# Adjacency row sums of two graphs from a ones column of the last product, in a fused four-layer graph network on eight cores

## The chip, the cores and the metric

The kernel runs on all 8 cores of one Trainium2 chip. Each core takes 4 of the 32 graphs and works through the whole network for them; the cores exchange nothing. The time is that of the slowest core, in device microseconds. One execution also has a profile, with the span of each core (from its first to its last instruction). The engines are TensorE (PE, matmuls; its weight loads are listed as PEld), VectorE (DVE), ScalarE (ACT), GpSimd (POOL) and SyncE (SP, which issues all the DMAs).

## The reference, cut to what matters

x and adj are 32 x 256 x 256. Four layers, each followed by x = layernorm(x + layer(x)):

```
L0:  q, k, v = x Wq^T + bq, x Wk^T + bk, x Wv^T + bv
     w = adj * exp(q k^T);  w = w / rowsum(w);  out = w v
L1:  a = adj * exp(leaky_relu(sj + si + ab));  t = a / (rowsum(a) + 1e-12)
     H = X Wk[0] + bk[0] + (t X) Wk[1] + bk[1] + (t t X) Wk[2] + bk[2];  out = relu(H)
L2:  hypergraph convolution with H = (adj != 0), relu, layer norm, the same convolution again, + x
L3:  deg = rowsum(adj);  agg = (adj x) / max(deg, 1e-6)
     out = relu([x, agg] W^T)
```

The change is in L3: in deg, and in how agg and the relu are computed for some of the graphs. L3 is reordered as relu(x Wa + (adj (x Wb)) / deg): the "own" part ya = x Wa and the "neighbours" part ag = adj yb with yb = x Wb.

## The kernel before, in words

A 256 x 256 matrix of a graph is a tile of 128 partitions x 2 x 256. Every product is made in a reduced-precision format with both factors split in a high and a low part: three matmuls (high x high, high x low, low x high) stand for one. So each operand of a product goes through two steps: name_hi (a rounding copy, on ACT) and name_lo (the difference, on DVE or POOL). On PE, high_terms (line 1009) issues the first two thirds of a product and low_terms (line 1016) the rest, with a wait for the low part between them. A product of two 256 x 256 matrices is 12 matmuls, 8 of high terms and 4 of low terms.

Each engine runs a list of steps, "step:graphs", written out by hand as a string (PE_ORDER, ACT_ORDER, DVE_ORDER, POOL_ORDER, lines 38 to 72); walk (line 74) calls them in that order, so the order of the strings is the order of the engine's queue. Steps wait for one another by semaphores. An engine executes in order: what stands behind a waiting step waits too. SP's order is that of the code at lines 250 to 292.

The steps of which the prediction speaks, with their engine:

- Head: fold_score and fold_biases (PE) make the combined score weights from the first two loads. layer1_aw (DVE, line 688) forms three tiny products from the loaded columns, and the last of them (line 695) completes the two dot products that fold_consts (PE, line 1054) spreads over the partitions; consts (DVE, line 682) takes the result out of PSUM, and v_hi (ACT, line 477) needs it for its bias. xT_lo (POOL, line 349) are the low parts of the four inputs.
- L0 of a graph: t, v, sT (PE: scores), eT (ACT: exp), pT (POOL: times adj), pT_hi (ACT), pT_lo (POOL, line 363), pv (PE, line 1151), z0 and stats0 (DVE), norm0 (POOL), x1 (ACT). xb (POOL) adds the bias of v to x. The value tile val has a column of ones at index D = 256 (memset at line 311, zero in the low part), so pv yields the row sums of w as its column 256, next to the product.
- L1: x1T, y2, siT, y10, z1, z2 (PE); scol, y0, w1, h1 (DVE); zs, e1, T_hi, y1 (ACT); T, T_lo (POOL). z1 uses the same ones column. Beside it HT, binv, gram, G_lo, dinv, drow prepare L2.
- L2: uT, h, y, u2 (PE); sq, r, r_hi, yf_hi (ACT); u, sqs, r_lo, hstat, yf, z3 (DVE); r_lo, yf_lo (POOL).
- L3: x3 (ACT: normalise), x3T (PE: 4 transposes), yb (PE, line 1302), yb_hi (ACT), yb_lo (DVE), ya (PE, line 1346), ag (PE, line 1354; ag_end for the second half of graph 3), z4 (DVE, last_layer at line 952: ends the layer and makes its statistics), norm4 (POOL), outp (ACT; DVE for the last tile), then the store.

SCALED = 2 parts the graphs in two kinds. For graphs 2 and 3, arow and aN scale the adjacency by 1/deg beforehand, so that ag is added onto ya in the same PSUM bank. For graphs 0 and 1 the adjacency stays as it is: ya lies in bank 0 and is copied out by own (ACT, line 613), ag lies in bank 1, and z4 scales it by 1/deg, adds, and applies the relu. For all four graphs deg is made so: SP loads adj a second time, untransposed, into the tile of xT (line 275, after all the other loads but W3T), adj_sum (ACT, line 524) sums its rows by two copies with an accumulator, and adeg (DVE, line 946) makes the maximum with 1e-6 and the reciprocal. zs overwrites the tile, so it waits for adeg.

ps[g] is the PSUM tile of graph g, 2 banks of 512 columns. weighted(g) are columns 0 to 257 of each bank; halves(g, b) are the two halves of bank b.

## Time and profile before

| | |
|---|---|
| median of the timed runs | 135.32 us (135.3 to 135.55, 3 runs) |
| profiled execution | 136.68 us |
| its span on the slowest core (0) | 133.9 us, so 2.78 us around it |
| spans of the eight cores | 132.4 to 133.9 us |
| PE, DVE, ACT, POOL busy on core 0 | 125.4 (94%), 109.4 (82%), 94.3 (70%), 95.6 us (71%) |
| DMA | 9.49 MB in all; the loads fill the first 30 us, the four second loads of adj are 256 KB each |

A row of the timeline gives the start, the busy time, the engine, the line of the kernel, what is written and read, the count of merged instructions, and in brackets the idle time of the engine before it with what ended it. A line can be that of a helper: 1013 is high_terms, 1020 low_terms, 1001 a whole product, 316 and 768 the low parts on POOL and DVE. Times on one core are from that core's first instruction.

### The profile page before, as it was taken

What the parts mean: (1) busy time and instruction counts of PE and PEld (TensorE: products, weight loads), DVE (VectorE), ACT (ScalarE), POOL (GpSimd) and SP (SyncE); (2) the same over time, 40 slices, a digit from 0 to 9 for tenths busy, and PEclk for the clock granted to TensorE, in tenths of its full rate; (3) what the DMA queues carried; (4) which work ended last, traced back from release to release, by engine and by line L of the source; (5) the groups of instructions that cost most, each with busy time, mean ns of one, the idle gap of its engine ahead of it and who ended that gap; (6) DMA issues with size and microseconds to landing.
All of it is one profiled execution on the core that took longest, in us unless ns stands there. A gap on an engine that the chain in (4) does not pass through costs nothing.

```text
span 133.8 us, 2827 instructions; the slowest of 8 cores (132.4 to 133.9 us)
## 1 busy us (share of the span) xinstructions
PE 125.4 (94%) x964; PEld 120.8 (90%) x964; DVE 109.8 (82%) x357; ACT 94.1 (70%) x200; POOL 95.5 (71%) x121
## 2 busy tenths in 40 slices
PE   6999799998989999999999999999999999999950
PEld 6998799997988799889989999899999999999940
DVE  0066988999989999998598879999779699987991
ACT  3056499999969998978828469896786308769450
POOL 4038277179999693599887999999998677645241
PEclk9999999999999999999999999999999999999996
DMA  4899999920000400000000000000000000000224
GB/s 124 196 295 302 347 288 366 312 96 0 5 2 0 157 5 0 0 2 0 5 0 0 0 0 5 0 2 0 0 5 0 0 2 5 0 0 0 78 78 157
DMA packets 5341, 9.49 MB, mean 71 GB/s; under 512 B 720, under 2 KB 2128, under 8 KB 5328
## 3 DMA queue, kind: packets, MB, share of 16 engines
q1 hardware_dynamic: 5328, 9.32, 22.2%
q8 instruction: 7, 0.11, 0.3%
q14 instruction: 6, 0.05, 0.1%
HBM read 8.27 MB, written 1.05 MB: 70 GB/s over the span
## 4 chain that ended last, share of the span: by engine, by line
PE 73%; DVE 13%; DMA 5%; issue 3%; SPq 2%; POOL 2%; POOLq 0%; DVEq 0%
PE ps L1013 30%; PE ps L1020 17%; PE ps L1001 13%; DMA cols<-in_cols 5%; PE ps L1316 3%; PE ps L1177 3%; SPq L241 1%; PE ps L1165 1%; PE ps L1170 1%; DVE sm L754 1%; POOL edge L316 1%; DVE dots L693 1%; SPq L244 1%; DVE sm L764 1%; DVE dots L695 1%
## 5 line engine op out<-in xcount | busy, mean ns | idle before, releaser
L322 POOL TENSOR_TENSOR sm<-sm,minus_half 128x2 f32<-128x2 f32 (+1 forms) x16 | 12.7, 794 | 8.0 <-DVE sm L765 7.6
L316 POOL TENSOR_TENSOR feat<-rest,feat 128x512 fp32r<-128x512 f32 x12 | 15.9, 1332 | 1.8 <-ACT feat L438 1.7
L438 ACT ACTIVATE feat<-rest 128x512 fp32r<-128x512 f32 x12 | 7.4, 628 | 5.6 <-DVE rest L922 4.3
L1001 PE MATMUL ps<-wk_hi,feat 128*128 128x512 f32 x32 | 10.6, 398 | 0.0
L316 POOL TENSOR_TENSOR feat<-wide,feat 128x512 fp32r<-128x512 f32 x4 | 5.1, 1282 | 7.0 <-ACT feat L438 7.0
L768 DVE TENSOR_TENSOR val<-ps,val 128x512 fp32r<-128x512 f32 x12 | 8.2, 684 | 2.0 <-ACT val L438 1.8
L361 POOL TENSOR_TENSOR bufa<-bufa,adjT 128x512 f32<-128x512 f32 x4 | 5.2, 1295 | 6.0 <-ACT bufa L494 6.0
L1013 PE MATMUL ps<-feat,edge 128*128 128x256 f32 x64 | 9.4, 289 | 0.0
L1013 PE MATMUL ps<-val,edge 128*128 128x258 f32 x64 | 9.3, 287 | 0.0
L438 ACT ACTIVATE val<-ps 128x512 fp32r<-128x512 f32 x12 | 7.2, 604 | 2.5 <-PE ps L1020 2.5
L1013 PEld LDWEIGHTS ps<-val,edge 128*128 128x128 f32 x64 | 8.2, 189 | 0.1
L1013 PEld LDWEIGHTS ps<-feat,edge 128*128 128x128 f32 x64 | 8.2, 189 | 0.1
L1013 PE MATMUL ps<-w_hi,edge 128*128 128x258 f32 x32 | 8.1, 291 | 0.0
L586 ACT ACTIVATE wide<-ps,cols 128x256 f32<-128x256 f32 x16 | 6.3, 472 | 2.5 <-PE ps L1020 2.5
L369 POOL TENSOR_TENSOR wide<-wide,adjT 128x512 f32<-128x512 f32 x4 | 5.2, 1291 | 3.9 <-ACT wide L556 3.9
L1013 PE MATMUL ps<-w_lo,edge 128*128 128x258 f32 x32 | 7.9, 282 | 0.0
L1013 PE MATMUL ps<-feat,w_hi 128*128 128x256 f32 x32 | 7.8, 284 | 0.0
L316 POOL TENSOR_TENSOR edge<-adjT,edge 128x512 fp32r<-128x512 f32 x4 | 5.6, 1409 | 2.8 <-ACT edge L438 2.8
L1013 PE MATMUL ps<-feat,w_lo 128*128 128x256 f32 x32 | 7.6, 278 | 0.0
L438 ACT ACTIVATE edge<-wide 128x512 fp32r<-128x512 f32 (+1 forms) x8 | 6.7, 842 | 0.9 <-POOL wide L369 0.9
L1001 PEld LDWEIGHTS ps<-wk_hi,feat 128*128 128x128 f32 x32 | 6.0, 189 | 1.5
L438 ACT ACTIVATE feat<-wide 128x512 fp32r<-128x512 f32 x4 | 2.4, 629 | 6.1 <-DMA wide<-in_xT 6.1
(229 smaller groups left out, 489.2 us busy)
## 6 DMA issues: line engine op xcount, KB each, us to landing
wide<-in_xT SPq DMA_DIRECT2D x4, 256.0 KB, 7.2
adjT<-in_adjT SPq DMA_DIRECT2D x4, 256.0 KB, 7.6
wide<-in_x SPq DMA_DIRECT2D x4, 256.0 KB, 10.0
wide<-in_adj SPq DMA_DIRECT2D x4, 256.0 KB, 12.2
out_x<-bufa SPq DMA_DIRECT2D x8, 128.0 KB, 1.9
rest<-in_aVT_Wk SPq DMA_DIRECT2D x1, 512.0 KB, 8.4
rest<-in_Wk SPq DMA_DIRECT2D x1, 512.0 KB, 10.5
st_w<-in_W1T SPq DMA_DIRECT2D x1, 512.0 KB, 10.6
```

The lines of the kernel that those rows point to most:

```text
L316: pool.tensor_tensor(lo, full, hi.bitcast(F32), ALU.subtract).then_inc(s[done], 1)
L322: pool.tensor_tensor(rstd[g][:, ts], veps[g][:, ts], minus_half[:, ts], ALU.pow).then_inc(s["rs"], 1)
L361: pool.tensor_tensor(E0[g], E0[g], adjT[g][:, :, :], ALU.mult).then_inc(s["pT"], 1)
L369: pool.tensor_tensor(E1[g], E1[g], adjT[g][:, :, :], ALU.mult).then_inc(s["T"], 1)
L438: act.activation(hi, full, ACT.Copy).then_inc(s[done], 1)
L586: last = act.activation(R2[g][:, k, :], hidden(g, k), ACT.Relu, bias=b1_col[:, k:k + 1])
L768: dve.tensor_tensor(lo, full, hi.bitcast(F32), ALU.subtract).then_inc(s[done], 1)
L1001: last = pe.matmul(out, lhs(k, a), rhs(k, b), start=(k == 0 and m == 0), stop=(k == kt - 1 and m == 2))
L1013: pe.matmul(out, lhs(i, k, a), rhs(i, k, b), start=(i % per_bank == 0 and k == 0 and m == 0), stop=False)
L1020: last = pe.matmul(out, lhs(i, k, a), rhs(i, k, b), start=False, stop=((i + 1) % per_bank == 0 and k == kt - 1))
L1177: last = pe.transpose(bank(g, 0)[:, d, tl(j)], X[:, j, tl(d)], ident[:, :])
L1316: last = pe.matmul(out, feat[g][:, a, k, tl(j)], w3[b][:, k, :], start=(n == 0 and k == 0 and m == 0), stop=(alone and n == len(outs) - 1 ...
```

## The change

- ag of graphs 0 and 1 multiplies adj with 258 columns of val instead of 256, so that the row sums of adj appear beside the product. Its output no longer goes into bank 1 but into columns 0 to 257 of both banks, over ya, so it waits for own, which copies ya out.
- z4 of graphs 0 and 1 takes the maximum with 1e-6 and the reciprocal of that column itself. It no longer waits for own (ag did).
- The second loads of adj of graphs 0 and 1, adj_sum:0 and :1, adeg:0 and :1, and the wait of zs:0 and :1 for adeg are gone. Graphs 2 and 3 keep theirs.
- z4 of graph 2 applies relu and addition in one instruction over both halves instead of one for each half. Graph 3 keeps its two.
- All four orders are written anew.

```diff
--- before.py
+++ after.py
@@ -36,39 +36,39 @@
 FILL = 4
 SCALED = 2
 PE_ORDER = """
-    warm_up:0 fold_score:0 fold_biases:0 fill:0 t:0 v:01 fold_consts:0 sT:0 v:23 t:12 pv:0 sT:1 t:3 gram:0
-    fold_layer1:0 sT:2 pv:1 drow:0 sT:3 gram:1 x1T:0 pv:2 y2:0 siT:0 gram:2 drow:1 pv:3 y10:0 drow:2 x1T:1 gram:3
-    z1:0 x1T:2 y2:12 siT:1 drow:3 z2:0 siT:2 x1T:3 spread_layer2:0 y10:12 z1:1 y2:3 z1:2 siT:3 z2:1 uT:0 y10:3 z2:2
-    arow:2 z1:3 uT:1 h:0 arow:3 z2:3 h:1 uT:2 y:0 h:2 uT:3 y:1 h:3 u2:0 y:23 x3T:0 u2:1 yb:0 u2:2 ya:0 u2:3 x3T:1
-    ag:0 x3T:2 yb:1 ya:1 x3T:3 yb:2 ag:1 ya:2 yb:3 ag:2 ya:3 ag:3 ag_end:0
+    warm_up:0 fold_score:0 fold_biases:0 fill:0 t:0 v:0 fold_consts:0 v:1 sT:0 v:2 t:1 v:3 pv:0 t:2 sT:1
+    fold_layer1:0 gram:0 t:3 sT:2 pv:1 drow:0 sT:3 x1T:0 gram:1 y2:0 pv:2 siT:0 pv:3 gram:2 drow:1 y10:0 x1T:1
+    gram:3 drow:2 z1:0 x1T:2 y2:12 siT:1 drow:3 z2:0 siT:2 x1T:3 y10:12 z1:1 y2:3 z1:2 siT:3 z2:1 arow:2
+    spread_layer2:0 y10:3 uT:0 z2:2 z1:3 uT:1 h:0 arow:3 z2:3 h:1 uT:2 y:0 h:2 uT:3 y:1 h:3 u2:0 y:23 x3T:0 u2:1
+    yb:0 u2:2 ya:0 u2:3 x3T:1 ag:0 yb:1 x3T:2 ya:1 x3T:3 yb:2 ag:1 ya:2 yb:3 ag:2 ya:3 ag:3 ag_end:0
 """
 ACT_ORDER = """
-    xT_hi:0 score_hi:0 value_hi:0 xT_hi:1 t_hi:0 xT_hi:23 v_hi:01 eT:0 HTb:0 v_hi:23 pT_hi:0 t_hi:1 HTb:1 t_hi:2
-    layer1_hi:0 eT:1 HTb:2 pT_hi:1 G_hi:0 t_hi:3 eT:2 adj_sum:0 x1:0 drow:0 pT_hi:2 layer2_w1_hi:0 eT:3 x1T_hi:0
-    adj_sum:1 G_hi:1 pT_hi:3 zs:0 y2_hi:0 x1:1 G_hi:2 e1:0 HTb:3 drow:1 y1:0 T_hi:0 x1T_hi:1 drow:2 x1:2 adj_sum:2
-    x1T_hi:2 G_hi:3 w1_hi:0 x1:3 drow:3 zs:1 y2_hi:1 e1:1 zs:2 y2_hi:2 x1T_hi:3 e1:2 adj_sum:3 T_hi:1 y1:1 T_hi:2
-    layer3_hi:0 y1:2 layer2_w2_hi:0 x2:0 w1_hi:1 x2_hi:0 zs:3 y2_hi:3 e1:3 w1_hi:2 T_hi:3 y1:3 x2:1 x2_hi:1 arow:2
-    u_hi:0 w1_hi:3 u_hi:1 r:0 x2:2 arow:3 x2_hi:2 sq:0 r_hi:0 x2:3 u_hi:2 r:1 aT_hi:0 x2_hi:3 sq:1 r_hi:1 r:2 u_hi:3
-    yf_hi:0 sq:2 r_hi:2 r:3 yf_hi:1 r_hi:3 sq:3 x3:0 x3T_hi:0 yf_hi:23 yb_hi:0 x3:1 aT_hi:1 x3:2 x3T_hi:1 own:0 x3:3
-    x3T_hi:2 aT_hi:2 yb_hi:12 aT_hi:3 x3T_hi:3 own:1 outp:0 yb_hi:3 outp:123
+    xT_hi:0 score_hi:0 value_hi:0 xT_hi:1 t_hi:0 xT_hi:23 v_hi:01 eT:0 HTb:0 pT_hi:0 t_hi:1 v_hi:2 layer1_hi:0
+    v_hi:3 HTb:1 t_hi:2 eT:1 HTb:2 G_hi:0 pT_hi:1 t_hi:3 adj_sum:2 eT:2 x1:0 drow:0 eT:3 x1T_hi:0 layer2_w1_hi:0
+    pT_hi:2 G_hi:1 x1:1 pT_hi:3 zs:0 y2_hi:0 adj_sum:3 G_hi:2 e1:0 HTb:3 drow:1 y1:0 T_hi:0 x1T_hi:1 x1:2 drow:2
+    G_hi:3 x1T_hi:2 w1_hi:0 layer3_hi:0 x1:3 zs:1 y2_hi:1 drow:3 e1:1 zs:2 y2_hi:2 x1T_hi:3 T_hi:1 y1:1 e1:2 T_hi:2
+    y1:2 x2:0 w1_hi:1 x2_hi:0 zs:3 y2_hi:3 arow:2 e1:3 w1_hi:2 T_hi:3 y1:3 x2:1 x2_hi:1 layer2_w2_hi:0 u_hi:0
+    w1_hi:3 u_hi:1 r:0 x2:2 x2_hi:2 sq:0 r_hi:0 r:1 r_hi:1 u_hi:2 x2:3 x2_hi:3 arow:3 aT_hi:0 sq:1 r:2 r_hi:2 u_hi:3
+    aT_hi:1 yf_hi:0 sq:2 r:3 sq:3 r_hi:3 yf_hi:1 x3:0 x3T_hi:0 yf_hi:23 yb_hi:0 aT_hi:2 x3:1 own:0 x3T_hi:1 x3:2
+    yb_hi:1 x3:3 x3T_hi:23 own:1 aT_hi:3 yb_hi:23 outp:0123
 """
 DVE_ORDER = """
-    start:0 score_col:0 score_cols:0 score_lo:0 bias_product:0 value_lo:0 layer1_aw:0 t_lo:0 consts:0 HT:0 binv:0
-    v_lo:0 HT:1 v_lo:1 HT:2 v_lo:2 binv:1 v_lo:3 HT:3 t_lo:1 z0:0 layer1_bias:0 binv:2 t_lo:2 stats0:0 layer1_lo:0
-    layer1_folded:0 dinv:0 G_lo:0 t_lo:3 z0:1 stats0:1 binv:3 adeg:0 x1T_lo:0 z0:2 scol:0 G_lo:1 dinv:1 adeg:1
-    y2_lo:0 stats0:2 dinv:2 z0:3 G_lo:2 layer2_gamma:0 y0:0 stats0:3 x1T_lo:1 w1:0 x1T_lo:2 scol:1 dinv:3 G_lo:3
-    scol:2 layer2_beta:0 adeg:2 y2_lo:1 h1:0 y2_lo:2 x1T_lo:3 adeg:3 stats1:0 y0:1 layer2_folded:0 y0:2 w1:1 scol:3
-    w1:2 y2_lo:3 h1:1 stats1:1 x2b:0 u:0 y0:3 h1:2 w1:3 u:1 stats1:2 x2b:1 h1:3 stats1:3 sqs:0 u:2 r_lo:0 x2b:23
-    hstat:0 sqs:1 u:3 r_lo:1 yf:0 hstat:1 sqs:2 yf:1 r_lo:2 z3:0 stats3:0 r_lo:3 sqs:3 hstat:2 yf:2 hstat:3 x3T_lo:0
-    z3:1 stats3:1 yf:3 z3:2 stats3:2 yb_lo:0 z3:3 stats3:3 x3T_lo:1 z4:0 x3T_lo:2 yb_lo:12 x3T_lo:3 z4:1 yb_lo:3
-    z4:23 z4_end:0 outp:3
+    start:0 score_col:0 score_cols:0 bias_product:0 score_lo:0 value_lo:0 layer1_aw:0 consts:0 t_lo:0 v_lo:0 HT:0
+    binv:0 v_lo:1 HT:1 binv:1 HT:2 t_lo:1 v_lo:2 z0:0 v_lo:3 binv:2 layer1_lo:0 t_lo:2 stats0:0 layer1_folded:0
+    dinv:0 G_lo:0 t_lo:3 z0:1 stats0:1 HT:3 x1T_lo:0 layer1_bias:0 G_lo:1 scol:0 binv:3 z0:2 dinv:1 y2_lo:0 stats0:2
+    dinv:2 z0:3 G_lo:2 stats0:3 y0:0 x1T_lo:1 layer2_gamma:0 w1:0 dinv:3 x1T_lo:2 scol:1 G_lo:3 layer2_beta:0 scol:2
+    y2_lo:1 adeg:2 h1:0 adeg:3 y2_lo:2 stats1:0 y0:1 x1T_lo:3 y0:2 w1:1 scol:3 x2b:0 w1:2 y2_lo:3 h1:1 stats1:1
+    layer2_folded:0 y0:3 u:0 h1:2 w1:3 u:1 stats1:2 x2b:1 h1:3 stats1:3 sqs:0 r_lo:0 u:2 hstat:0 sqs:1 yf:0 r_lo:1
+    u:3 x2b:2 hstat:1 x2b:3 r_lo:2 yf:1 sqs:2 z3:0 stats3:0 sqs:3 hstat:2 r_lo:3 yf:2 hstat:3 x3T_lo:0 yf:3 z3:1
+    stats3:1 z3:2 yb_lo:0 stats3:2 z3:3 stats3:3 x3T_lo:1 z4:0 x3T_lo:2 yb_lo:1 x3T_lo:3 yb_lo:2 z4:1 yb_lo:3 z4:23
+    z4_end:0 outp:3
 """
 POOL_ORDER = """
-    xT_lo:0123 pT:0 xb:0 pT_lo:0 xb:1 pT:1 norm0:0 pT_lo:1 pT:2 xb:2 pT_lo:2 norm0:1 pT:3 xb:3 pT_lo:3
-    layer2_w1_lo:0 T:0 norm0:2 T_lo:0 layer2_gsum:0 norm0:3 w1_lo:0 T:12 T_lo:1 norm1:0 layer3_lo:0 T_lo:2 w1_lo:1
-    x2_lo:0 T:3 w1_lo:2 norm1:1 T_lo:3 x2_lo:1 u_lo:0 w1_lo:3 u_lo:1 norm1:2 layer2_w2_lo:0 x2_lo:2 norm1:3 r_lo:0
-    aN:2 u_lo:2 x2_lo:3 norm2:0 r_lo:1 aN:3 u_lo:3 norm2:1 yf_lo:0 aT_lo:0 r_lo:2 norm3:0 r_lo:3 norm2:2 yf_lo:1
-    norm2:3 yf_lo:2 norm3:1 yf_lo:3 norm3:2 aT_lo:1 norm3:3 aT_lo:2 norm4:0 aT_lo:3 norm4:123 norm4_end:0
+    xT_lo:0123 pT:0 pT_lo:0 xb:01 pT:1 xb:2 pT_lo:1 norm0:0 xb:3 pT:23 norm0:1 pT_lo:23 layer2_w1_lo:0 T:0 norm0:2
+    T_lo:0 norm0:3 w1_lo:0 layer2_gsum:0 T:1 T_lo:1 T:2 norm1:0 T_lo:2 w1_lo:1 layer3_lo:0 x2_lo:0 T:3 norm1:1
+    w1_lo:2 T_lo:3 x2_lo:1 u_lo:0 w1_lo:3 u_lo:1 norm1:2 layer2_w2_lo:0 x2_lo:2 r_lo:0 norm1:3 u_lo:2 aN:2 x2_lo:3
+    norm2:0 r_lo:1 u_lo:3 norm2:1 yf_lo:0 aT_lo:0 r_lo:23 norm3:0 norm2:2 yf_lo:1 norm2:3 yf_lo:23 norm3:1 aT_lo:1
+    norm3:23 aT_lo:2 aN:3 aT_lo:3 norm4:0123 norm4_end:0
 """
 
 def walk(order, steps):
@@ -209,8 +209,8 @@
         gam_part, beta_part = [w_bc[0][:, 1, :], w_bc[1][:, 1, :]], w_bc[2][:, 1, :]
         mm_w2_sum, mm_w2b = bank(0, 1)[:, 0], bank(0, 1)[:, 1]
 
-        ld_xT, ld_x, ld_A, ld_N = [
-            [sem(f"{name}_{g}") for g in range(G)] for name in ("ld_xT", "ld_x", "ld_A", "ld_N")]
+        ld_xT, ld_x, ld_A = [[sem(f"{name}_{g}") for g in range(G)] for name in ("ld_xT", "ld_x", "ld_A")]
+        ld_N = {g: sem(f"ld_N_{g}") for g in range(SCALED, G)}
         stored = sem("stored")
 
         names = """xT_hi xT_lo xb v_ps ccol v_hi v_lo t_ps t_hi t_lo sT_ps eT pT pT_hi pT_lo pv_ps z0
@@ -272,7 +272,7 @@
             packed("ld_layer2", b2_bc[:, :], "b2")
 
 
-            for g in range(G):
+            for g in range(SCALED, G):
                 sp.wait_ge(s["xT_lo"], g + 1)
                 load(xT, "adj", g, ld_N)
 
@@ -541,7 +541,8 @@
             def zs(g):
                 act.wait_ge(s["siT_ps"], g + 1)
 
-                act.wait_ge(s["adeg"], g + 1)
+                if g >= SCALED:
+                    act.wait_ge(s["adeg"], g - SCALED + 1)
                 for t in range(NT):
                     last = act.activation(E1[g][:, t, :].rearrange("p (b n) -> p b n", b=2), ps[g][:, :, DY:DY + P],
                                           ACT.Prelu, bias=sj_col[g][:, t:t + 1], alpha=0.2)
@@ -944,24 +945,33 @@
                 low_part(val[g][:, 1, :, 0:D], bank(g, 1), val[g][:, 0, :, 0:D], "yb_lo")
 
             def adeg(g):
-                dve.wait_ge(s["asum"], g + 1)
+                dve.wait_ge(s["asum"], g - SCALED + 1)
                 dve.tensor_scalar(rsum3[g], rsum3[g], 1e-6, None, ALU.max).then_inc(dve_own, own("amax"))
                 settled("amax")
                 dve.reciprocal(rinv3[g], rsum3[g]).then_inc(s["adeg"], 1)
 
             def last_layer(g, tiles_, b, ready):
 
+                summed = [ps[g][:, t, 0:D] if g < SCALED else bank(g, b)[:, t] for t in range(NT)]
                 dve.wait_ge(s["ag_ps"], ready)
                 if g < SCALED:
-                    dve.wait_ge(s["own"], g + 1)
+                    dve.tensor_scalar(rsum3[g], ps[g][:, :, D], 1e-6, None, ALU.max).then_inc(dve_own, own("amax"))
+                    settled("amax")
+                    dve.reciprocal(rinv3[g], rsum3[g]).then_inc(dve_own, own("ainv"))
+                    settled("ainv")
                     for t in tiles_:
-                        dve.scalar_tensor_tensor(bank(g, 1)[:, t], bank(g, 1)[:, t], rinv3[g][:, t:t + 1], R3[g][:, t, :],
+                        dve.scalar_tensor_tensor(summed[t], summed[t], rinv3[g][:, t:t + 1], R3[g][:, t, :],
                                                  ALU.mult, ALU.add).then_inc(dve_own, own("zs4", t))
-                for t in tiles_:
-                    if g < SCALED:
-                        settled("zs4", t)
-                    dve.scalar_tensor_tensor(R3[g][:, t, :], bank(g, b)[:, t], 0.0, X3[g][:, t, :], ALU.max, ALU.add)\
-                        .then_inc(dve_own, own("z4", t))
+                if g == G - 1 or g < SCALED:
+                    for t in tiles_:
+                        if g < SCALED:
+                            settled("zs4", t)
+                        dve.scalar_tensor_tensor(R3[g][:, t, :], summed[t], 0.0, X3[g][:, t, :], ALU.max, ALU.add)\
+                            .then_inc(dve_own, own("z4", t))
+                else:
+                    for t in tiles_:
+                        ended["z4", t] = ended["all"] + 1
+                    dve.scalar_tensor_tensor(R3[g], bank(g, b), 0.0, X3[g], ALU.max, ALU.add).then_inc(dve_own, own("z4", 0))
                 for t in tiles_:
                     settled("z4", t)
                     dve.bn_stats(stats[g][t], R3[g][:, t, :]).then_inc(dve_own, own("st", t))
@@ -972,7 +982,7 @@
                 mean_and_variance("4", g, slice(tiles_[0], tiles_[-1] + 1))
 
             def z4(g):
-                last_layer(g, (0, 1) if g < G - 1 else (0,), 1 if g < SCALED else 0, g + 1)
+                last_layer(g, (0, 1) if g < G - 1 else (0,), 0, g + 1)
 
             def z4_end(_):
                 last_layer(G - 1, (1,), 1, G + 1)
@@ -1188,7 +1198,7 @@
                 last.then_inc(s["drow_ps"], 1)
 
             def arow(g):
-                pe.wait_ge(s["adeg"], g + 1)
+                pe.wait_ge(s["adeg"], g - SCALED + 1)
                 pe.wait_ge(s["w1"], g + 1)
                 for j in range(NT):
                     last = pe.transpose(bank(g, 1)[:, 0, tl(j)], rinv3[g][:, j:j + 1].to_broadcast([P, P]), ident[:, :])
@@ -1320,7 +1330,7 @@
 
             def neighbours_part(g, outs):
                 for n, (i, out) in enumerate(outs):
-                    last = product(out, lambda k, a: edge[g][:, a, k, tl(i)], lambda k, b: val[g][:, b, k, 0:D], NT)
+                    last = product(out, lambda k, a: edge[g][:, a, k, tl(i)], lambda k, b: val[g][:, b, k, :], NT)
                 return last
 
             def neighbours_onto(g, outs):
@@ -1355,7 +1365,8 @@
                 if g < SCALED:
                     pe.wait_ge(s["aT_lo"], g + 1)
                     pe.wait_ge(s["yb_lo"], g + 1)
-                    neighbours_part(g, halves(g, 1)).then_inc(s["ag_ps"], 1)
+                    pe.wait_ge(s["own"], g + 1)
+                    neighbours_part(g, weighted(g)).then_inc(s["ag_ps"], 1)
                 else:
                     neighbours_onto(g, last_layer(g)).then_inc(s["ag_ps"], 1)
 
```

## Rows read from the trace of the kernel before

**Rows 1.** Spans and mean granted clock of four cores:

```profile
core 0: 133.9 us, clock 0.991
core 1: 132.5 us, clock 0.994
...
core 6: 133.4 us, clock 0.996
core 7: 133.8 us, clock 0.991
```

**Rows 2.** Timeline of PE: fold_consts on cores 0, 1, 6 and 7, in that order:

```profile
14.41 0.38 PE L1057 MATMUL ps<-dots,ones 128*128 128x2 f32 x2 [1.19 <-DVE dots L695]
...
12.84 0.38 PE L1057 MATMUL ps<-dots,ones 128*128 128x2 f32 x2
...
13.65 0.28 PE L1057 MATMUL ps<-dots,ones 128*128 128x2 f32 x2
...
14.31 0.39 PE L1057 MATMUL ps<-dots,ones 128*128 128x2 f32 x2 [1.15 <-DVE dots L695]
```

**Rows 3.** Windows, core 0: window, length, busy PE, PEld, DVE, ACT, POOL; clock, DMA:

```profile
14.41:37.94 23.53, 22.89 (x188) 22.52 (x188) 21.73 (x89) 21.70 (x56) 15.81 (x15) 1.00 0.56 186
37.94:62.60 24.66, 24.07 (x163) 21.59 (x161) 23.46 (x78) 21.56 (x49) 19.52 (x20) 1.00 0.07 22
62.60:87.32 24.72, 24.51 (x195) 23.60 (x193) 21.07 (x51) 17.67 (x36) 22.49 (x21) 1.00 0.01 1
```

**Rows 4.** Timeline of PE, core 0: the four rows behind a wait:

```profile
31.44 0.74 PE L1020 MATMUL ps<-val,edge 128*128 128x258 f32 x4 [0.63 <-POOL edge L316]
...
38.48 0.43 PE L1218 MATMUL ps<-ident,sm 128*128 128x128 f32 x2 [0.38 <-DVE sm L838]
...
44.57 0.40 PE L1187 MATMUL ps<-ident,sm 128*128 128x128 f32 x2 [0.22 <-issue]
...
86.14 1.20 PE L1020 MATMUL ps<-w_hi,work 128*128 128x258 f32 x8 [0.21 <-DVE work L768]
```

**Rows 5.** Timeline of POOL, PE and DVE, core 0, 10 to 14.4 us:

```profile
10.58 3.77 POOL L316 TENSOR_TENSOR feat<-wide,feat 128x512 fp32r<-128x512 f32 x3 [1.88 <-ACT feat L438]
...
11.14 0.64 PE L1020 MATMUL ps<-v_lo,feat 128*128 128x258 f32 x4
...
12.58 0.65 PE L1020 MATMUL ps<-v_hi,feat 128*128 128x258 f32 x4
13.18 1.18 DVE L695 TENSOR_TENSOR dots<-dots 128x1 f32<-128x1 f32 x1
```

**Rows 6.** Timeline of DVE and POOL, core 6, the same steps:

```profile
11.76 0.16 DVE L695 TENSOR_TENSOR dots<-dots 128x1 f32<-128x1 f32 x1
...
12.39 2.54 POOL L316 TENSOR_TENSOR feat<-wide,feat 128x512 fp32r<-128x512 f32 x2 [0.88 <-ACT feat L438]
```

**Rows 7.** One line of the kernel: adj_sum, nanoseconds min, median and max:

```profile
L527 ACT ACTIVATE wide<-wide x8: 406/413/434, 30.6 to 56.5; 128x256 f32<-128x256 f32 x8
```

**Rows 8.** Timeline of DVE, core 0: HT:1 with the step behind it, z0:1, stats0:1:

```profile
17.27 0.41 DVE L799 TENSOR_SCALAR_CACHE_REDUCE GB<-adjT 128x256 fp32r<-128x256 f32 x1
...
17.94 0.69 DVE L768 TENSOR_TENSOR val<-ps,val 128x512 fp32r<-128x512 f32 x1
...
32.22 0.17 DVE L784 RECIPROCAL sm<-ps 128x2 f32<-128x2 f32 x1
...
34.40 0.76 DVE L764 TENSOR_SCALAR sm<-sm 128x2 f32<-128x2 f32 x1
35.08 0.16 DVE L765 TENSOR_SCALAR sm<-sm 128x2 f32<-128x2 f32 x1
```

**Rows 9.** Timeline of DVE and PE, core 0, the end:

```profile
122.80 0.88 DVE L958 SCALAR_TENSOR_TENSOR ps<-ps,sm,rest 128x256 f32<-128x256 f32 x2
...
126.28 0.76 DVE L963 SCALAR_TENSOR_TENSOR rest<-ps,bufb 128x256 f32<-128x256 f32 x2
...
128.72 0.40 PE L1338 MATMUL ps<-val,edge 128*128 128x256 f32 x2
```

## Prediction

> **What bounds the kernel now.** I read the spans of the eight cores first. Cores 0 and 7 end last, at 133.9 and 133.8 us, core 6 at 133.4 and core 1 at 132.5 [rows 1]. Then I looked for the place where they part. The small product fold_consts (line 1057), with which graph 0's scores can start, begins at 14.41 us on core 0, at 14.31 on core 7, 13.65 on core 6 and 12.84 on core 1 [rows 2]. Span less that start is 119.5, 119.5, 119.75 and 119.7 us. So what a core loses before fold_consts it keeps to its end, and the rest takes the same time on each. That is what one expects of an engine that is dense from there on, and the windows of core 0 show which: TensorE (PE) is busy 22.89 of 23.53, 24.07 of 24.66 and 24.51 of 24.72 us in the three stretches from 14.41 to 87.32, at a granted clock of 1.00 [rows 3]. Its idle time there is 0.64 + 0.59 + 0.21 = 1.44 us.
>
> That idle time is four waits, of 0.63, 0.38, 0.22 and 0.21 us [rows 4]: pv:1's low terms for POOL's pT_lo:1, siT:0 for DVE's scol:0, drow:2 (the profile says "issue"; by the code it is G_lo:2 or dinv:2 on DVE), and y:0's low terms for DVE's r_lo:0. A matmul is issued every 0.12 us but its modelled time is 0.28 (four take 0.64 = 3 x 0.12 + 0.28 [rows 5]), so each stop also empties the pipe for 0.28 - 0.12 = 0.16 us. In PE time they cost 0.79 + 0.54 + 0.38 + 0.37 = 2.08 us. That is all that a new order can win between 14.4 and 126 us.
>
> The head is the other place. On core 0, PE ends v:1 at 13.23 and waits 1.19 us for the two dot products that DVE makes from the column load [rows 2, 5]. These are instructions on one or two elements per partition, and the last took 1.18 us; it ended at 14.36, when the third of POOL's three subtractions of 1.26 us did (10.58 + 3.77 = 14.35) [rows 5]. On core 6 the same DVE instruction took 0.16 us, as POOL's subtractions left a gap until 12.39 [rows 6].
>
> **The change, part by part.**
>
> Loads and row sums. Two loads of 256 KB, four ACT row sums (0.41 us each, 1.65 in all [rows 7]) and adeg:0 and adeg:1 on DVE go; zs:0 and zs:1 lose a wait. None of the four PE waits is on these, so by themselves they are worth nothing; they give ACT and DVE room. The loads come last in their queue but for W3T, so nothing at the head lands sooner. adeg's maximum comes back in z4:0 and z4:1, read from PSUM, with a reciprocal: about 0.16 us each by a row of that size [rows 8], 0.4 us per graph with the hand-overs. It is blocked by nothing there (ends: 0.3 to 0.8).
>
> The ones column. 24 matmuls become 258 columns wide instead of 256. Nothing measurable: 0.
>
> ag:0 and ag:1 now wait for own (ACT's copy of the own part out of the bank that the product now overwrites). Behind a waiting ag stands all of PE. own:0 moves to right behind x3:1, and x3T:1, which PE runs just before ag:0, needs x3:1 too; own takes as long as the four transposes of x3T:1 and their hand-over, so 0 (ends 0 to 0.3 each). For ag:1, own:1 stands behind x3T_hi:2 and 3, while PE has yb:2 (12 matmuls, 1.44 us) to do: 0.
>
> Graph 2's relu. Two 128x256 instructions take 0.76 us together [rows 9]; one DVE pass over 128x512 takes 0.69 [rows 8]. But bn_stats of the first half then has to wait for the whole. 0, within 0.1 either way.
>
> The order at the head. fold_consts moves ahead of v:1. Where the dot products are late, PE stops after v:0 and the 12 matmuls of v:1 (1.44 us), which lay in front of the wait, now lie behind it. On core 0 the stall grows from 11.78 to 14.41 and PE has done 1.44 us less at its end: +1.44 on cores 0 and 7, nearly as much on core 1, which has 1.4 us in hand [rows 1, 2]. Where they are early, as on core 6 (ready at 11.92 [rows 6]), it costs nothing, and consts and v_hi:0 come sooner by the length of v:1.
>
> What it depends on is whether the long DVE times come back. The row shows a two-element instruction that ends with POOL's subtraction [rows 5]. The Trainium skill ("SBUF — State Buffer", section "Who interferes with whom") says that a DVE instruction with two SBUF inputs contends with a GpSimd instruction that reads SBUF, and that the holder keeps the ports for its whole instruction. By that rule the delay comes back whenever POOL's three subtractions run without a gap, and the sum below stands at -0.24; taken as an accident of one execution, the sum would be -1.68. The trace agrees with the rule: 1.18 us beside a gap-free POOL, 0.16 in a gap.
>
> The orders behind it. With PE 1.44 us later and pT_lo:0 now ahead of xb on POOL and x1:0's norm now behind pT_lo:1, I follow graph 1: PE needed pT_lo:1 at 30.65 and got it at 31.44 [rows 4]. sT:1, eT:1 and pT:1 now come 1.2 to 1.44 us later, but pT_lo:1 no longer stands behind norm0:0 and is ready at about 31.4 as before, while PE gets there at 31.9 to 32.1. The 0.79 us wait goes. siT:0 now has pv:2 ahead of it instead of y2:0 directly, which covers 0.54; drow:2 stands behind x1T:1 and gram:3 instead of straight behind y10:0 and covers 0.38; on DVE, r_lo:0 now comes straight behind sqs:0, ahead of u:2, which covers 0.37. So -2.08.
>
> New waits. In front of y2:0 the old order had pv:2, the new one has not. From the end of pv:1, PE has 2 transposes, sT:3 (12), x1T:0 (4), gram:1 (8) and the first 4 matmuls of y2:0, 30 in all, 3.6 us, before it needs x1T_lo:0. DVE needs 0.2 us of hand-over, z0:1 and stats0:1 (32.22 to 35.24 less the 0.59 by which one instruction was held up, 2.43), HT:3 (0.67 from its first instruction to the next step, 17.27 to 17.94) and x1T_lo:0 (0.69): 3.99 us [rows 8]. PE waits +0.4; with the hold-up 1.0. POOL has xb:3, pT:2, pT:3 and two norms ahead of pT_lo:2; four steps at 1.26 us [rows 5] are 5.0 us, against 3.6 + 0.4 + 20 x 0.12 = 6.4 us, that PE has to do until pv:2's low terms, so I take 0 (end 0.5). In the other places that I followed, margins were within 0.2 us either way: 0 (end 0.6 together).
>
> Sum on core 0: +1.44 - 2.08 + 0.4 = -0.24 us, with bounds from -1.0 to +1.3. The profiled execution took 136.68 us, span 133.9 and 2.78 around it; so 136.44 there. The median of the timed runs, 135.32, is 1.36 us lower; the difference is carried over: 135.1 us. That is just at what a measurement of this kernel can tell from no change, about 0.2% or 0.27 us.
>
> **The rivals.**
>
> A. No late dot products on the core that ends last. Then +1.44 is not paid: -2.08 + 0.4 = -1.68, 133.6 us. For it: the delay is a race, lost by two of eight cores in the profiled execution, and the timed runs are 1.36 us shorter. Against it: one core of eight suffices, and nothing in the change touches the race (ACT's first steps and POOL's four xT_lo are as before). 133.6 to 134.6.
>
> B. Slower: the stall is paid and not given back. The price is 1.44 + 0.4, less 0.37 for y:0 only: +1.5 us, 136.8; half-way 136.2. It decides at pT_lo:1 and siT:0: if POOL and DVE move back by the same 1.44 us as PE, because graph 0's eT and pT start 1.2 us later, the waits of 0.79 and 0.54 are found again. For it: DVE is busy 21.73 of 23.53 us in that stretch [rows 3] and has little room to catch up. Against it: pT_hi:0 used to stand behind v_hi:2 and 3 and no longer does, so pT_lo:0 is not later at all.
>
> C. Slower: the end. DVE runs without a gap from 122.80 to the last step, and PE's last matmul ends at 129.12 [rows 9]. The 0.4 us of z4:1's two new instructions then lies on the path, before yb_lo:3, z4:2 and all that follows: +0.4 - 0.24 = +0.2, 135.5. It decides if x3T_lo:3 does not come sooner than in the old order; in the new one x3T_hi:3 stands ahead of own:1, aT_hi:3 and yb_hi:2 on ACT.
>
> D. It does nothing: PE is dense, the row sums were hidden, old waits are exchanged for new ones of the same size: 135.3.
>
> **How the numbers follow.** Forecast 0.42, with its own range 134.5 to 135.7: 0.17 faster, 0.17 within 0.2%, 0.08 slower. A 0.28, faster. B 0.16, slower. C 0.06, slower. D 0.08, same. Together faster 0.45, same 0.25, slower 0.30. The range takes in A's value and B down to its half-way: 133.6 to 136.4; left out are the far end of B and surprises.
>
> **What would show it.** fold_consts on each core: 14.3 to 14.4 behind a stall of 2.6 us on those where POOL's subtractions run together, straight behind v:0 on the others. pv:1's low terms, siT:0, drow:2 and y:0's low terms without a wait; y2:0's second half with one of about 0.4 us for x1T_lo:0; z4:1 starting before 122.8. Wrong I would be if the stall reached the late waits undiminished (B), if DVE's order made new waits of more than 1 us behind y2:0, or if the clock fell in the longer stall (right after the old one, less than half as long, it reads 1.00 [rows 3]).

## The result and the profile after

The changed kernel is slower. It took 138.63 and 139.14 us against 135.3 to 135.55 before, a ratio of 1.026 (1.021 to 1.031). On a second chip it was 139.94 against 136.0 us (1.029, 1.022 to 1.035). The forecast was 135.1 us, in a range of 133.6 to 136.4. Ratios here leave out executions in which something slowed a core or a die (143.46 and 147.88 us after, 147.25 before); medians and counts of cores take in all.

The profiled execution took 139.14 us, of it 137.2 us the span of core 3 (before: 133.9 us on core 0 [rows 1]). Spans and mean granted clock of four cores after:

```profile
core 0: 134.6 us, clock 0.989
...
core 3: 137.2 us, clock 0.987
...
core 6: 134.6 us, clock 0.998
core 7: 135.0 us, clock 0.992
```

Two things are to be seen: every core is longer (134.5 and more, before 132.4 to 133.9), and one is longer than the rest. PE's timeline on core 0 answers to [rows 4] first: pv:1's low terms, siT:0, drow:2 and y:0's low terms start with no wait, as predicted, and only pv:2's low terms (the second row) wait, 0.23 us for POOL.

```profile
29.40 0.64 PE L1030 MATMUL ps<-val,edge 128*128 128x258 f32 x4
...
36.41 0.75 PE L1030 MATMUL ps<-val,edge 128*128 128x258 f32 x4 [0.23 <-POOL edge L316]
36.99 0.38 PE L1228 MATMUL ps<-ident,sm 128*128 128x128 f32 x2
...
44.56 0.38 PE L1197 MATMUL ps<-ident,sm 128*128 128x128 f32 x2
...
86.21 1.13 PE L1030 MATMUL ps<-w_hi,work 128*128 128x258 f32 x8
```

A new wait stands where no step of the prediction put one: siT:2 for DVE's scol:2, 1.26 to 1.27 us on seven cores and 2.38 on core 3. PE's timeline, core 6, then core 3:

```profile
53.05 0.43 PE L1228 MATMUL ps<-ident,sm 128*128 128x128 f32 x2 [1.27 <-DVE sm L839]
...
54.27 0.43 PE L1228 MATMUL ps<-ident,sm 128*128 128x128 f32 x2 [2.38 <-DVE sm L839]
```

What DVE did ahead of scol:2 on core 3, with POOL beside it (timelines of DVE, then POOL):

```profile
49.80 0.82 DVE L732 TENSOR_SCALAR w_bc<-st_w,cols 128x256 f32<-128x256 f32 x1
50.55 0.95 DVE L735 SCALAR_TENSOR_TENSOR w2b_bc<-st_w,cols,w2b_bc 128x256 f32<-128x256 f32 x1
51.42 0.95 DVE L738 SCALAR_TENSOR_TENSOR w_bc<-st_w,cols,w_bc 128x256 f32<-128x256 f32 x1
52.48 1.53 DVE L742 TENSOR_TENSOR w2b_bc<-w2b_bc,w_bc 128x256 f32<-128x256 f32 x1
53.94 0.14 DVE L838 COPY sm<-ps 128x2 f32<-128x2 f32 x1
54.01 0.20 DVE L839 TENSOR_SCALAR sm<-ps,e_const 128x2 f32<-128x2 f32 x1
...
49.69 0.78 POOL L414 TENSOR_TENSOR w_bc<-gam_w 128x256 f32<-128x256 f32 x1
50.43 0.79 POOL L415 TENSOR_TENSOR w_bc<-gam_w 128x256 f32<-128x256 f32 x1
51.30 0.80 POOL L417 TENSOR_TENSOR w_bc<-w_bc 128x256 f32<-128x256 f32 x1
52.48 1.26 POOL L369 TENSOR_TENSOR wide<-wide,adjT 128x512 f32<-128x512 f32 x1 [0.38 <-ACT wide L557]
```

The change swapped scol:2 and layer2_beta:0 on DVE and moved POOL's layer2_gsum behind w1_lo:0, and these two now run together. Each step of layer2_beta shown ends 0.15 to 0.3 us behind one of POOL's; the four last from 49.80 to 54.01 us. The first three are as long as this on all eight cores. The fourth, which begins together with a further step of POOL, T:1, is long on core 3 alone; on the other seven it takes 0.42 or 0.43 us. On core 0 the two also begin together, and there POOL's step is the longer one (1.55 us against 1.26 on core 3).

Windows of core 3 (window, length, busy PE, PEld, DVE, ACT, POOL; clock, DMA) show the granted clock behind the longer wait: it fell to its lower level, 0.50 of full speed.

```profile
52.00:54.00 2.00, 0.00 (x0) 0.00 (x0) 1.90 (x3) 0.40 (x1) 1.36 (x2) 1.00 0.00 0
54.00:56.00 2.00, 1.73 (x9) 1.56 (x10) 1.93 (x9) 0.82 (x3) 0.00 (x0) 0.81 0.00 0
56.00:58.00 2.00, 2.00 (x6) 1.53 (x6) 1.97 (x6) 1.52 (x4) 0.41 (x1) 0.50 0.00 0
```

The wait alone does not settle that. In the second profile of this kernel (run 1) core 6 waits the same 2.38 us at the same place, its clock stays at 1.00 in every window from 50 to 62 us, and its span is 135.8 us.

### The profile page after: what moved, and what is told of

Same layout as the page of the kernel before. It is cut to its first block, busy times and chain, and to the rows that moved or that the text cites. A ratio compares the mean times of both kernels' runs of the same rounds, so it can differ in the third digit from the quotient of the medians.

```text
span 137.2 us, 2812 instructions; the slowest of 8 cores (134.5 to 137.2 us)
## 1 busy us (share of the span) xinstructions
PE 127.2 (93%) x964; PEld 121.5 (89%) x964; DVE 109.9 (80%) x356; ACT 93.4 (68%) x192; POOL 93.5 (68%) x121
## 4 chain that ended last, share of the span: by engine, by line
PE 57%; POOL 14%; DVE 12%; issue 9%; DMA 3%; ACT 2%; POOLq 0%; SPq 0%; DVEq 0%
PE ps L1023 21%; PE ps L1030 13%; PE ps L1011 10%; POOL bufa L361 4%; DMA rest<-in_Wqb 3%; PE ps L1326 3%; POOL wide L356 3%; POOL sm L322 2%; PE ps L1036 2%; POOL feat L316 2%; POOL w_lo L421 2%; PE ps L1187 1%; DVE w2b_bc L742 1%; POOL edge L316 1%; DVE rest L858 1%
## 5 line engine op out<-in xcount | busy, mean ns | idle before, releaser
L322 POOL TENSOR_TENSOR sm<-sm,minus_half 128x2 f32<-128x2 f32 (+1 forms) x16 | 12.1, 754 | 7.0 <-DVE sm L766 6.8
L1011 PE MATMUL ps<-wk_hi,feat 128*128 128x512 f32 x32 | 11.9, 440 | 0.0
L1011 PEld LDWEIGHTS ps<-wk_hi,feat 128*128 128x128 f32 x32 | 6.9, 215 | 1.7
L316 POOL TENSOR_TENSOR edge<-wide,edge 128x512 fp32r<-128x512 f32 x4 | 5.2, 1289 | 4.7 <-ACT edge L438 4.7
L1011 PE MATMUL ps<-wk_lo,feat 128*128 128x512 f32 x16 | 7.1, 441 | 0.0
```

Source lines behind the costliest of these rows:

```text
L316: pool.tensor_tensor(lo, full, hi.bitcast(F32), ALU.subtract).then_inc(s[done], 1)
L322: pool.tensor_tensor(rstd[g][:, ts], veps[g][:, ts], minus_half[:, ts], ALU.pow).then_inc(s["rs"], 1)
L1011: last = pe.matmul(out, lhs(k, a), rhs(k, b), start=(k == 0 and m == 0), stop=(k == kt - 1 and m == 2))
```

## The experiments

Theory P: the loss on all cores is layer2_beta beside layer2_gsum. Theory M, formed after the first runs: single late cores come from meetings of DVE with POOL, begun by a load that lands late. Theory F: late columns at fold_consts, the first step of my own sum. Rivals: the clock falls on single cores by itself (R, N), or the new products cost the time.

**1. The changed kernel again**, the control.

> The changed kernel itself, timed beside the others. Theory (DVE's layer2_beta, now ahead of scol:2, runs beside POOL's layer2_gsum and keeps siT:2 waiting): PE waits 1.2 to 2.4 us before siT:2 on every core, spans of 134.4 to 135.7 us, about 2% above the kernel before; a core whose wait is over 2 us may show the clock at its lower level behind it. Rival (late dot products in the head, the +1.44 us of the prediction): fold_consts at 14.3 us on the cores that end last.

139.94 us (before 136.0, 17 executions). Median core 135.2 against 133.0, mean of the slowest cores 138.3 against 134.0, and 12 of 48 cores above 136 where before has 0 of 136. So of the 4.3 us in spans about 2.2 lie on all cores and 2.1 on single ones, called late cores below. The slowest core of this profile, core 1 with 137.2 us, shows none of the causes found below: its first weights land late (PE stands 0.76 us), and the 16 matmuls of fold_score behind them take 4.88 us, on the other seven cores 2.69 to 3.60.

**2. POOL's order undone.**

```diff
-norm0:3 w1_lo:0 layer2_gsum:0 T:1
+norm0:3 layer2_gsum:0 w1_lo:0 T:1
```

> Only POOL's order: layer2_gsum ahead of w1_lo:0, into POOL's idle time near 46.5 us; DVE's order stays as changed. Theory of the shared port: layer2_beta has one POOL instruction beside it instead of four, takes about 2.2 us instead of 3.4, siT:2 waits 0 to 0.3 us instead of 1.27, time 1.2 to 1.4 us below the changed kernel. If only the position of scol:2 counts: no difference.

The median core fell to 133.8 (-1.4), the wait of 1.3 us went, and layer2_beta is short again (timeline of DVE, core 0; the same two lines as above, then scol:2):

```profile
51.11 0.47 DVE L738 SCALAR_TENSOR_TENSOR w_bc<-st_w,cols,w_bc 128x256 f32<-128x256 f32 x1
51.68 0.43 DVE L742 TENSOR_TENSOR w2b_bc<-w2b_bc,w_bc 128x256 f32<-128x256 f32 x1
52.02 0.15 DVE L838 COPY sm<-ps 128x2 f32<-128x2 f32 x1
```

P holds. The Trainium skill ("SBUF — State Buffer", section "Who interferes with whom") says that a DVE instruction with two SBUF inputs contends with GpSimd's reads and that the one that comes second is blocked for the whole of the other; the rows agree: 0.95 against 0.47 us, and each step's end just behind one of POOL's. Core 3's 1.53 against 0.43 us agrees too, but only single cores have it. The time, though, did not fall by the 1.2 to 1.4 us expected: its median was 140.42 (137.12 in the one execution without a late core), with 7 of 48 cores at 137.3 to 140.2, the others at 134.7 or less. The profiled execution has two of them. Core 7 (timelines of POOL, DVE, PE):

```profile
22.39 1.30 POOL L356 TENSOR_TENSOR wide<-wide,bv_bc 128x512 f32<-128x512 f32 x1 [1.49 <-DMA wide<-in_x]
25.15 1.52 POOL L361 TENSOR_TENSOR bufa<-bufa,adjT 128x512 f32<-128x512 f32 x1 [1.47 <-ACT bufa L494]
39.27 2.38 POOL L408 TENSOR_TENSOR w_lo<-st_w,w_hi 128x1024 fp32r<-128x1024 f32 x1
...
22.67 1.04 DVE L806 TENSOR_SCALAR sm<-sm 128x2 f32<-128x2 f32 x1
24.23 2.99 DVE L714 TENSOR_TENSOR wk_lo<-rest,wk_hi 128x512 fp32r<-128x512 f32 x3
39.44 2.22 DVE L811 TENSOR_TENSOR work<-adjT,work 128x2 fp32r<-128x2 f32 x1
...
43.08 1.13 PE L1175 MATMUL ps<-work,GB 128*128 128x258 f32 x4 [2.18 <-DVE bufb L789]
```

xb:1 starts late because x's second graph lands late; binv:2 (1.04 for 0.16) and then layer1_lo (2.99 for 1.89, beside pT:1) meet POOL; DVE, 2.5 us behind core 0, reaches binv:3's product on two columns just behind POOL's layer2_w1_lo and takes 2.22 us for 0.15; PE stands for 2.18 and the clock falls to 0.50 behind it. Before that PE had stood 0.72 us and, for x1T_lo:0 in front of y2:0's second half, 1.38 us, with the clock at 1.00. Core 6 has the same chain, with 1.39 us at y2:0 and 0.60 at the end, and there the clock fell behind the 1.39 (0.50 from 38 to 40 us). In the kernel before that product ran 4.5 us ahead of layer2_w1_lo, on the cores of the changed kernel that are not late 1.65. This is theory M.

**3. DVE's order undone alone.**

```diff
-G_lo:3 layer2_beta:0 scol:2 y2_lo:1
+G_lo:3 scol:2 layer2_beta:0 y2_lo:1
```

> Only DVE's order: scol:2 ahead of layer2_beta:0, as in the kernel before. If the exchange alone made the wait, siT:2 no longer waits and the time falls by 1.4 us. My theory puts it on the 3.4 us that layer2_beta takes beside POOL's layer2_gsum (1.9 us in the kernel before): then siT:2 no longer waits, but y2_lo:1 stands behind layer2_beta now and y10:1 waits for it, 0.5 to 1.8 us, so the time falls by 0 to 1 us.

143.2 us. The wait went on to y10:1, which needs y2_lo:1 (PE, core 0):

```profile
54.79 0.47 PE L1011 MATMUL ps<-wk_hi,feat 128*128 128x512 f32 x1 [2.20 <-DVE val L769]
```

So the swap by itself is not the cause. All cores wait 2.20 us there; behind it the clock stays at 1.00 on core 0 and falls on core 1.

**4. layer2_beta moved further back.**

```diff
-G_lo:3 layer2_beta:0 scol:2 ... x1T_lo:3 y0:2
+G_lo:3 scol:2 ... x1T_lo:3 layer2_beta:0 y0:2
```

> The changed kernel with DVE's layer2_beta moved from ahead of scol:2 to behind x1T_lo:3; POOL's layer2_gsum stays where the change put it. Theory P (the 1.3 us wait of siT:2 on every core is layer2_beta, made long by POOL's layer2_gsum beside it, ahead of scol:2): the wait at siT:2 is gone and none takes its place at y10:1; layer2_beta takes 1.9 to 2.6 us in its new place; median core about 133.8 as with POOL's order undone (changed kernel 135.2). The single late cores of 137 to 140 stay, since the head isn't touched; time 137 to 141. Rival S (scol:2 is late for another reason, or the wait goes on to y10:1 or z2 as it did when scol:2 was put ahead of layer2_beta): median core 135.0 or more, a PE wait of over 1 us between 52 and 62 us.

The wait went, but the median core stayed at 135.0: P's number was missed. In the new place layer2_beta took 3.2 us on core 0, where 1.9 to 2.6 were expected, its last step 1.49 beside another step of POOL; the loss came back as one wait of 0.33 to 0.35 us and many smaller ones between 60 and 69 us. DVE is nearly full there, which fits, but no run tests it: moving the step did not help, taking away POOL's company did.

**5. The new products alone**, with the orders of before but for own:0 and own:1, which stand earlier on ACT.

> The kernel before with the changed products (ones column, no second load, no adj_sum and adeg for graphs 0 and 1, graph 2's relu in one step) in its old orders; only own:0 and own:1 stand earlier on ACT, since ag waits for them. If the new orders are the loss and the products are free: the time of the kernel before, within 0.4 us. If the products cost something (reciprocals in z4, ag behind own): 0.4 to 1 us above it. PE waits as before: pT_lo:1, siT:0, drow:2, y:0.

137.05 us, ratio 1.007 (1.004 to 1.011), median core 134.5, no late cores to speak of (1 of 96). All eight profiled cores wait 0.89 us at yb:2's low terms for x3T_lo:2, behind z4:0. Timelines of DVE and PE, core 0:

```profile
115.21 0.15 DVE L958 TENSOR_SCALAR sm<-ps 128x2 f32<-128x2 f32 x1
115.39 0.17 DVE L960 RECIPROCAL sm<-sm 128x2 f32<-128x2 f32 x1
...
118.04 1.16 DVE L765 TENSOR_SCALAR sm<-sm 128x2 f32<-128x2 f32 x1
...
119.92 0.74 PE L1030 MATMUL ps<-w_hi,feat 128*128 128x256 f32 x4 [0.89 <-DVE feat L769]
```

Maximum and reciprocal are 0.38 us, as predicted; the rest is one more meeting: they push a step of 0.17 us into a step of POOL that starts at 117.89. In the changed kernel's order that step takes 0.17.

**6. z4:0 behind x3T_lo:2**, in the kernel of run 5.

```diff
-x3T_lo:1 z4:0 x3T_lo:2 yb_lo:12
+x3T_lo:1 x3T_lo:2 z4:0 yb_lo:12
```

> The new products with the orders of before (137.05 us against 136.0 for before), and z4:0 moved behind x3T_lo:2 on DVE. If the 0.9 us PE wait for x3T_lo:2 (z4:0 is longer by a maximum and a reciprocal and waits for its product) is what the new products cost, this wait goes and the time is 136.0 to 136.4. If the end of the kernel waits for z4 instead, or the products cost elsewhere, it stays at 136.8 or more.

139.94 us. DVE idles 2.02 us for x3T:2's high part, so all behind it is late, and PE stands 2.17 us in front of ag:1; the clock falls on five of the eight cores and stays at 1.00 on the other three. My reading that this wait was the products' price was too simple, and the order was right as it was.

**7. The old products with the new orders** (row sums put back among their neighbours, POOL as in run 2).

> The old last products (second loads of the adjacency, their row sums on ACT and DVE, graph 2's relu in two steps) with the changed kernel's orders, POOL's layer2_gsum ahead of w1_lo:0, adj_sum and adeg of graphs 0 and 1 put back at their old places among their neighbours. The new products alone cost 1.0 us (137.05 against 136.0), of it 0.9 us as a PE wait for x3T_lo:2 behind z4:0's maximum and reciprocal. If the orders alone are worth what the four old PE waits cost, less what the last stage adds, the median core is 132.2 to 132.8 (before 133.0). If adj_sum and adeg no longer find room in the new orders, zs:0 or siT:1 waits for them and it is 133.5 to 134.5. Single late cores of 137 to 140 in either case, time 137 to 141.

141.72 us, median core 136.0: y10:0 waits 1.3 us for DVE's y2_lo:0 on every core. So the new orders cost more with the row sums back in; the two halves of the change are not independent.

**8. and 9. Theory M cut at its last and at its first link**, both in the kernel of run 2.

```diff
-HT:3 x1T_lo:0 layer1_bias:0 G_lo:1 scol:0 binv:3
+HT:3 x1T_lo:0 binv:3 layer1_bias:0 G_lo:1 scol:0
```

> Built on the kernel with POOL's layer2_gsum ahead of w1_lo:0; on DVE binv:3 moves ahead of layer1_bias, G_lo:1 and scol:0. Theory M (a chain of meetings on single cores: the second graph's rows of x land late, xb:1 then runs beside binv:2, layer1_lo beside pT:1 takes 2.99 us and not 1.89, DVE runs 2.5 us behind, and binv:3's last 128x2 product meets POOL's layer2_w1_lo and takes 2.22 us and not 0.15; PE then stands for 2.2 us and its granted clock is 0.50 for some us): binv:3's product now starts about 1.9 us earlier and runs before layer2_w1_lo even on a late core, so no PE wait of 2.2 us there and no core above 137; late cores keep the 1.5 us of layer1_lo (135 to 136). Most cores 133.4 to 134.1 as in the kernel it is built on. Time 136 to 138, median near 136.8. Rival R (the clock falls on single cores on its own): in most runs one core stays at 137 to 140 and the time stays at 139 to 142.

```diff
-pT_lo:0 xb:01 pT:1 xb:2 pT_lo:1
+pT_lo:0 xb:0 pT:1 xb:12 pT_lo:1
```

> Built on the kernel with POOL's layer2_gsum ahead of w1_lo:0; on POOL xb:1 moves behind pT:1 (xb:0 pT:1 xb:1 xb:2). Theory M: the trigger is gone, since POOL no longer waits for the second graph's rows of x between 21 and 23 us: binv:2's first step takes 0.16 us and layer1_lo 1.89 us on every core, binv:3's product 0.15 us, all cores 133.2 to 134.3 with a clock of 0.99 or more, no core above 136; time 135.8 to 136.8. pT_lo:1 comes about 1.3 us later on POOL, which pv:1 has to spare or pays with up to 0.5 us (then cores 133.8 to 134.8). Rival R (the clock falls on single cores on its own): in most runs one core stays at 137 to 140, time 139 to 142.

With binv:3 early the late cores are still there (9 of 48, 3 above 137) but none above 137.5, and the profiled one has layer1_lo at 2.98 us and the product at 0.15. The median, 138.96 us, missed the expected 136 to 138. With xb:1 late 1 core of 72 is above 136, the median 137.53 us (135.8 to 136.8 expected); pv:1 pays 0.6 us for pT_lo:1, so the other cores are at 134.3. M's links hold, its times came out too low. Against R speaks that cutting the first link took the late cores away; but a stall and a fall of the clock do not go together strictly: the late core of run 8 stands 0.72, 1.38 and 1.40 us, with its clock at 1.00 throughout.

**10. and 11. The late load moved ahead**, in the changed kernel and in the kernel of run 2.

```diff
+load(x, "x", 1, ld_x)
 packed("ld_bk", bufb[2][:, :, :].rearrange("p t n -> p (t n)"), "bk01")
 packed("ld_bk", bufb[3][:, 0, :], "bk2")
-for g in range(1, G):
+for g in range(2, G):
```

> The changed kernel, with one load moved: the rows of x of the second graph are asked for ahead of the two small layer-1 bias loads (384 KB) and not behind them. Theory M (single late cores come from these rows landing late): POOL waits under 0.5 us for them, layer1_lo takes 1.89 us and binv:3's product 0.15 us on every core, and no core is above 136.5; the wait of 1.3 us at siT:2 stays on all cores, so cores stay at 134.4 to 135.7. Time 137.0 to 137.8, against 139.9 for the changed kernel, all of that difference from the single cores. Rival R (the clock falls on single cores on its own): the time stays at 139 to 142 with one core at 137 to 140.

> The same moved load in the kernel with POOL's layer2_gsum ahead of w1_lo:0. Theory M and theory P together (1.3 us on all cores from layer2_beta beside layer2_gsum, the rest from single cores): all cores 133.2 to 134.1, no core above 136, time 135.6 to 136.4, level with the kernel before on the same chip (ratio 0.997 to 1.005). If something else of the change still costs, the cores stay within this but the time is 137 or more.

All 16 profiled cores have layer1_lo at 1.89 and the product at 0.15, yet 9 of 48 and 4 of 64 cores are above 136 (140.12 and 138.28 us). The fastest executions, without a late core, took 137.18 and 136.29 us. M had forecast no late core here, so there is a second source. The profiled execution of run 11 caught it on core 2 (139.2 us): timelines of DVE, POOL and PE, then windows.

```profile
12.39 0.16 DVE L693 TENSOR_TENSOR cols<-cols 128x2 f32<-128x2 f32 x1 [2.11 <-DMA cols<-in_cols]
12.59 1.11 DVE L695 TENSOR_TENSOR dots<-cols 128x2 f32<-128x2 f32 x1
13.74 1.18 DVE L697 TENSOR_TENSOR dots<-dots 128x1 f32<-128x1 f32 x1
...
12.42 2.48 POOL L317 TENSOR_TENSOR feat<-wide,feat 128x512 fp32r<-128x512 f32 x2 [1.00 <-ACT feat L439]
...
14.98 0.58 PE L1068 MATMUL ps<-dots,ones 128*128 128x2 f32 x2 [2.57 <-DVE dots L697]
```

```profile
14.00:16.00 2.00, 1.02 (x5) 1.02 (x6) 1.32 (x4) 0.08 (x1) 0.91 (x1) 0.63 1.02 342
16.00:18.00 2.00, 2.00 (x11) 2.00 (x11) 1.90 (x7) 0.67 (x2) 0.00 (x0) 0.50 0.97 312
18.00:20.00 2.00, 2.00 (x11) 2.00 (x11) 1.62 (x10) 0.76 (x2) 0.00 (x0) 0.50 1.00 338
```

This is the stall of [rows 2, 5], 2.57 instead of 1.19 us as I had worked out, and the clock at 0.50 behind it.

**12. fold_consts' move alone**, in the kernel before.

```diff
-v:01 fold_consts:0 sT:0
+v:0 fold_consts:0 v:1 sT:0
```

> The kernel before with one move of the change alone: PE's fold_consts ahead of v:1. Theory F (with late columns PE stands at fold_consts for 2.6 us and not 1.2 us, and the granted clock then falls to half for some 5 us): on most cores nothing changes (132 to 134), but in a third to a half of the executions one core stands at fold_consts for 2.0 us or more, with a clock under 0.985 and a span of 136.5 to 140; median time 136 to 139, with the runs split in two groups, 135.3 to 136.5 and 138 to 141. Rival N (late cores have nothing to do with fold_consts): as before, 135.3 to 137, no core above 136.5 more often than in the kernel before.

138.25 us against 135.73 for before, 5 of 6 executions with a core at 135.8 to 136.8 and a clock under 0.985; the sixth took 135.96. One of the two late cores of the profiled execution stands 2.57 us at fold_consts; the other stands 1.8 us for qk_hi, which this move doesn't explain. F holds in part: before, 2 of 11 executions had such a core, so the 2.5 us is how often a core is late, and the stall is shown on one core. The windows of core 1, where [rows 3] read 1.00 behind the shorter stall:

```profile
14.00:16.00 2.00, 2.00 (x12) 2.00 (x13) 1.95 (x13) 0.75 (x2) 0.00 (x0) 0.64 0.99 316
16.00:18.00 2.00, 2.00 (x11) 2.00 (x11) 1.97 (x7) 0.76 (x2) 0.00 (x0) 0.51 0.98 329
```

**13. to 15. fold_consts put back**, by the reverse of that diff, in the kernels of runs 10 and 11, and in the latter with score_lo:0 ahead of bias_product:0 again.

> The changed kernel with x's second graph loaded ahead of the layer-1 biases (as in x1_load_after) and fold_consts back behind v:1. Theory F with theory M: no core above 136.5 (3 of 48 at most, 9 of 48 without the second step), cores 134.4 to 135.7, time 136.9 to 137.8: what is left of the loss is the wait of 1.3 us at siT:2 on all cores. Rival N: one core at 137 to 140 in half of the executions, time 138 to 142.

> The same two steps in the kernel with POOL's layer2_gsum ahead of w1_lo:0. With all three causes gone: cores 133.2 to 134.3, none above 136, time 135.6 to 136.6, ratio to before 0.998 to 1.006. Rival N: as x1_load_gsum, 136.3 to 141.3 with one core of 137 to 139 in half of the executions.

> As head_gsum, and score_lo:0 is back ahead of bias_product:0 on DVE, whose second step took 0.16 to 1.2 us ahead of it. PE's wait for the low score weights (0.2 to 0.7 us on about half of the profiled cores) goes: cores 133.0 to 134.0, the time 0.1 to 0.4 us under head_gsum, ratio to before 0.994 to 1.004. If the head waits for its loads anyway, no difference from head_gsum.

142.16, 140.73 and 140.37 us: both theories missed. DVE's consts:0 had moved ahead of t_lo:0 with PE's step, so DVE now idles 2.05 us for fold_consts (core 0 of run 14; 2.27 in run 13), and t:1 waits 1.8 us for its operand on every core; and behind it the clock fell on four of the eight profiled cores of run 13, and on four of run 14. Half of a coupled move, undone, made a wait of its own.

**16. combined**: the kernel of run 11 with score_lo:0 first and z4:0 behind x3T_lo:2.

> As the run before it, with two more steps put back or moved on DVE: score_lo:0 ahead of bias_product:0 again (PE waited 0.2 to 0.7 us for the low part of the score weights on some cores), and z4:0, with its new maximum and reciprocal, behind x3T_lo:2 (PE stood about 0.4 us in small gaps at x3T:2 and yb:2). If both are on the path: 0.3 to 0.7 us less than the run before it, cores 132.7 to 133.7, time 135.0 to 135.9, ratio to before 0.992 to 1.0. If the gaps come back at x3T:1's own low half (z4:0 frees a PSUM bank later) it is equal to the run before it.

141.12 us: the z4 step fails as in run 6 (2.6 us in front of ag:1 on every core).

**17. and 18. The columns loaded earlier**: in the kernel of run 11 with score_lo:0 ahead of bias_product:0, and in the kernel before.

```diff
 load(xT, "xT", 0, ld_xT)
 packed("ld_value", flat(st_vT), "WvT")
+packed("ld_cols", cols[:, 0:LOADED], "cols")
 load(xT, "xT", 1, ld_xT)
 load(xT, "xT", 2, ld_xT)
 load(xT, "xT", 3, ld_xT)
-packed("ld_cols", cols[:, 0:LOADED], "cols")
```

> The changed kernel with POOL's layer2_gsum ahead of w1_lo:0, x's second graph loaded ahead of the layer-1 biases, the columns (9.5 KB) loaded ahead of the second xT, and score_lo:0 ahead of bias_product:0 again; fold_consts stays where the change put it, ahead of v:1. Theory F with theories M and P: DVE waits less than 0.5 us for the columns, PE stands at fold_consts under 0.3 us on every core, cores 133.0 to 134.0, none above 136 (2 of 48 at most), time 135.2 to 136.2, ratio to before 0.996 to 1.003. Rival N (late cores have another cause): in half of the executions one core at 137 to 139 as in x1_load_gsum, time 137 to 141.

> The kernel before with its columns loaded ahead of the second xT. Theory F: the stall of 1.2 us at fold_consts goes from the cores that have it, the slowest core of an execution is at 133.0 to 133.6 and not at 133.4 to 134.4, and the few executions with a core above 135.5 go; time 135.0 to 135.6, 0.2 to 0.6 us under before. Rival: the third and fourth xT land later for it, t:1 waits, no gain.

136.52 us against 135.79, ratio 1.005 (1.002 to 1.008); median core 133.3, none of 72 above 136, no wait at fold_consts. Two of its 9 executions have a core at 135.7 or 135.9, of run 11's 8 five had one at 135.7 or more. Four edits part this kernel from the changed one, and it ran on another chip than run 11, so the columns' share is not isolated. The changed products and orders, with P, M and F answered, thus come within 0.7 us of before, and no version tried beats it. In the kernel before the earlier load gave 135.57 us, 0.998 (0.996 to 1.000): the slowest core fell from 133.6 to 133.4 in executions without a late one, but 3 of 12 executions still had a core at 136.7 to 137.1 (before, 2 of 20). F had forecast that these go; they did not.

## Why the prediction was wrong

The failed step is the one that put the remaining order changes down to "In the other places that I followed, margins were within 0.2 us either way". One was not: POOL's layer2_gsum came to lie beside DVE's layer2_beta, ahead of scol:2. It costs 1.3 us at siT:2 on seven cores and 2.4 on one, and 1.4 us of span (run 2). From [rows 5] I knew that a step of DVE can be held up by one of POOL's, and looked for it at the head only. Which steps POOL runs beside DVE was never listed for the new order.

The second failed term is the gain of 2.08 us. Without the stall and without the new wait the cores were to be 1.68 us shorter; in run 2 the median core is at 133.8, 0.8 us longer than before. Core 2 there starts like core 6 of before, is 0.80 us ahead of it at z1:0 (44.81 against 45.61 us), 0.45 ahead at 112.6, and level at the last matmul (128.19 and 128.11 us). So the waits were taken away and their time was given back behind them, the last 0.5 us of it in the tail behind z4:0; what gave it back is not shown, the gaps are too small to be listed.

The third failed step is the price at fold_consts. The stall was worked out as 2.6 us and measured 2.57. But I took its price as +1.44 with the clock at 1.00, and named a fall of the clock only as a way to be wrong. It fell on the one core of run 12 that shows the stall, and the move costs 2.5 us there, with a late core in 5 of 6 executions: the time of eight cores is that of the slowest. That this race is what makes a core late in most executions of the changed kernel is not shown. Its two profiled executions have no such stall (fold_consts at 12.00 us on core 0, as rival A supposed), nor theory M's chain; both were seen in its variants only.

Right by their own steps: the four old waits are gone; zs' row sums, the ones column and own's wait cost nothing visible; z4's two steps are 0.38 us with their hand-overs. The wait of 0.4 us forecast in front of y2:0's second half is not listed: between 33.64 and 33.99 PE has one gap of about 0.2 us. On the late cores of run 2 it was 1.38 us, near the 1.0 that was given for a held-up step. The count ahead of pv:2's low terms names two norms and prices three steps and pT_lo:2 only; the wait there came out at 0.23 to 0.36 us. Two of the prediction's own signs of being wrong came true: a new wait of over 1 us behind y2:0, and a fall of the clock behind the longer stall (runs 11 and 12).

Of the rivals, B came nearest in sign, but the stall did not pass through to pT_lo:1 and siT:0. C's kind of cost, z4's two steps ahead of a low part that PE needs, was real with the old orders (run 5), but behind z4:0, not z4:1, and a meeting with POOL made it 0.89 us instead of 0.4.

Open: how the single late cores of the changed kernel divide between the late load of x, the late columns and the late first weights (core 1 in run 1), which no run touches; why the clock falls behind a stall on one core and not on another; the 0.8 us on all cores that is left in run 2; what part of the last 0.7 us in run 17 lies in the cores (0.5 us by the median core, 0.2 by the slowest) and what around them.

## What to carry to other kernels

When an order written by hand changes, list for the new order which steps of POOL run beside which DVE steps that read two SBUF operands, for the whole kernel and for a late load too; a step of 0.15 us took 2.22 beside one of 2.38. Price a stall of PE with what may follow it (a clock at half for some us), and on eight cores by the slowest: a race that one core in eight loses sets the time. Undo coupled moves together: half an undo made waits of 1.3 to 2.2 us.

## What the runs showed of the hardware

Behind the same stall the clock fell on some cores and not on others. In run 14 every core waits 1.8 us at t:1; these are windows of core 0:

```profile
18.00:20.00 2.00, 0.90 (x5) 0.93 (x6) 1.93 (x12) 1.61 (x5) 0.06 (x1) 0.85 0.96 298
20.00:22.00 2.00, 2.00 (x12) 2.00 (x11) 1.07 (x8) 0.85 (x3) 1.31 (x2) 0.50 1.07 380
```

and of core 2:

```profile
18.00:20.00 2.00, 1.58 (x13) 1.62 (x14) 1.93 (x12) 1.93 (x5) 0.00 (x0) 1.00 0.78 259
20.00:22.00 2.00, 2.00 (x19) 2.00 (x18) 1.43 (x7) 1.87 (x6) 1.99 (x2) 1.00 1.05 366
```

The granted clock is 0.50 on cores 0, 1, 5 and 7 and 1.00 throughout on the other four. Behind the 1.27 us of siT:2 it fell on none of the seven cores of the changed kernel that had it; behind 2.38 us there it fell on core 3 and, in run 1, not on core 6. At the lower level (1.2 GHz) matmuls issue every 0.21 us instead of 0.12 (run 11's core 2). I had expected two-operand steps of DVE alone to meet POOL, but 128x2 steps with a single tensor did too: binv:2's 1.04 us for 0.16, a step behind z4:0 1.16 for 0.17. The same section of the Trainium skill says that tensor_scalar, copy and cast can contend where they run in a mode that uses both ports. That the two met POOL agrees: the first ends at 23.71 us and POOL's xb:1 at 23.69, the second at 119.20 and POOL's step at 119.18. In which mode they ran no row shows.
